# Parameter and constant transfers held back until the first token piece has landed

## The chip, the cores and the metric

The kernel runs on one core of a Trainium2 chip. Its time is device microseconds (us) of the slowest core, here the only one, for one execution. The engines are named as the profile names them: PE (TensorE, with PEld for its weight loads), DVE (VectorE), ACT (ScalarE), POOL (GpSimd) and SP (SyncE), which only issues transfers.

## What is computed

One block of a vision network on an image x of 1 x 96 x 48 x 48, in float32. With C = 96 channels and 2304 pixels (tokens):

```python
x = x + conv(_ln_c(x))                 # layer norm over the channels of each pixel, then attention over channels
t = _to_tokens(x)                      # 2304 tokens of 96
t = t + ffn(_ln_t(t))                  # 4 experts of width 384, the best 2 by gate, gelu between
# conv: qkv = w_qkv x + b -> 2x2 max pool -> 3x3 depthwise convolution -> q, k normalised over the 576 pixels
#       attn = q k^T * temperature (8 heads of 12 channels), four top-k softmaxes (6, 8, 9, 9 kept), times v,
#       gelu, repeated 2x2, w_proj + b_proj
```

## The kernel before

The 2304 pixels are laid out as 20 tiles of up to 120 pixels: five blocks of pooled pixels (`NB` = 5), each in the four phases of the 2x2 pooling (`PH` = 4). The host hands the image over twice: channel-major as `x` (900 KB) and pixel-major as `xt`, from which each tile is one 120 x 96 piece of `xte` on chip. One 97 x 523 table `par` holds the projection weights, biases, convolution taps and scalars and goes to the tile `pars`; one table `const` goes to `cst`, in two parts: the identity matrix for the transposes (columns 0 to 127) and the rest (block masks, thresholds, the centring matrix).

Each engine's program is written by hand, in order, with semaphores between engines; what stands behind a waiting instruction on the same engine waits too.

- SP issues `xt` in four pieces of 4, 4, 6 and 6 tiles (L312; semaphores `xt_in[0]` to `xt_in[3]`), waits for the second piece (L313), and then issues `x` (L314), `w1` (L315), `b1` (L317) and `w2` (L318).
- ACT issues, as the first things in its program, the identity (L392, semaphore `ident_in`), the 96 rows of `pars` (L393), its 97th row (L394, both on `par_in`) and the rest of `cst` (L395, `cst_in`). Its arithmetic follows: normalising tile 1 (L398 as called from L410), copying the transposed block 0 out of PSUM (L403), and so on.
- DVE takes statistics of tiles 0 to 3 when `xt_in[0]` is there (L628), starts their reciprocal square roots, and weaves the statistics of tiles 4 to 7 into them, which wait for `xt_in[1]`. The result `nmr` (L621) releases the normalising of block 0 on DVE (L635), ACT (L398) and POOL (L342).
- POOL, after its part of that, builds three of the diagonal matrices of the convolution (L338), which wait for `ident_in` and `par_in`.
- PE runs 16 matmuls on zeros while it has nothing to do (L994), transposes block 0 (`turn(0)`, L949, needs the identity), waits for `par_in` (L998), projects block 0 to q, k and v (L990), transposes block 1, waits for `cst_in` (L1004), multiplies the centring matrix with the gate's weights (L1005), and goes on with the projections. Later stages are the convolutions (L968, L980), the attention scores, the output projection, and the experts (L936, L937, L940, L1152), which take from about 48 us to the end.

```python
sp.wait_ge(xt_in[1], 16)                                  # L313
sp.dma_start(xs[:, :], x).then_inc(x_in, 16)              # L314
...
pe.wait_ge(ident_in, 16)                                  # L995
turn(0)
idle(2, 0)
pe.wait_ge(par_in, 32)                                    # L998
...
turn(1)
pe.wait_ge(cst_in, 16)                                    # L1004
```

Of the kernel before, what the change touches and what calls it, by code (L numbers as in the profile page):

```python
# [125 lines left out]
def build(nc, x, xt, par, b1, w1, w2, const, scratch, out):  # L126
    ctx = ExitStack()
    with ctx:
# [3 lines left out]
        def sem(name):  # L132
            return ctx.enter_context(nc.semaphore(name))
# [73 lines left out]
        xt_in = [sem(f"xt_in{i}") for i in range(len(XT_PIECES) - 1)]  # L207
# [101 lines left out]
        @block.sync  # L309
        def _(sp):  # L310
            for i, (a, b) in enumerate(zip(XT_PIECES, XT_PIECES[1:])):
                sp.dma_start(xte[:, a * C:b * C], xt[:, a * C:b * C]).then_inc(xt_in[i], 16)  # L312
            sp.wait_ge(xt_in[1], 16)  # L313
            sp.dma_start(xs[:, :], x).then_inc(x_in, 16)  # L314
            sp.dma_start(w1s[0:C, :].rearrange("p (e h) -> p e h", e=E),  # L315
                         w1.rearrange("e d h -> d e h")).then_inc(w1_in, 16)
            sp.dma_start(w1s[C:C1, :], b1).then_inc(w1_in, 16)  # L317
            sp.dma_start(w2s[:, :].rearrange("p (j d) -> p j d", d=C),  # L318
                         w2.rearrange("e (t p) d -> p (e t) d", p=128)).then_inc(w2_in, 16)

            sp.wait_ge(gate_copied, 1)
            sp.dma_start(scratch, gate_t[:, :]).then_inc(gate_out, 16)
            sp.wait_ge(gate_out, 16)
            for c in range(NB):
                rows = scratch[c * PH * E:(c + 1) * PH * E, :].rearrange("a b -> (a b)")
                sp.dma_start(spread_gates(c), rows.unsqueeze(0).broadcast_to([C, E * CH])).then_inc(gb_in[c], 16)
                if c == 0:
                    sp.wait_ge(gb_in[0], 16)
            for c in range(NB):
                sp.wait_ge(acc[c], E + 1)  # L330
                sp.dma_start(out[:, c * CH:(c + 1) * CH], cols(xs, c)).then_inc(out_done, 16)
            sp.wait_ge(out_done, 16 * NB)
# [57 lines left out]
        @block.scalar  # L390
        def _(act):
            act.dma_start(cst[:, 0:K_BLK], const[:, 0:K_BLK]).then_inc(ident_in, 16)  # L392
            act.dma_start(pars[0:C, :], par[0:C, :]).then_inc(par_in, 16)  # L393
            act.dma_start(pars[C:C1, :], par[C:C1, :]).then_inc(par_in, 16)  # L394
            act.dma_start(cst[:, K_BLK:K_END], const[:, K_BLK:K_END]).then_inc(cst_in, 16)  # L395
# [843 lines left out]
```

## Time and profile before

| | us |
|---|---|
| time, median of 3 executions | 136.88 |
| the three | 139.41, 136.88, 135.43 |
| the profiled execution, its time | 135.59 |
| the profiled execution, its span | 133.5 |

A fourth execution is the profiled one. Its span runs from its first to its last instruction; its time holds 2.09 us more, which lie around the span. All times of a row count from the span's start. In the profile, "idle before <- X" gives the time for which an engine had nothing to do ahead of an instruction, and what ended it.

### The profile page before, as it was taken

What the parts mean: (1) busy time and instruction counts of PE and PEld (TensorE: products, weight loads), DVE (VectorE), ACT (ScalarE), POOL (GpSimd) and SP (SyncE); (2) the same over time, 40 slices, a digit from 0 to 9 for tenths busy, and PEclk for the clock granted to TensorE, in tenths of its full rate; (3) what the DMA queues carried; (4) which work ended last, traced back from release to release, by engine and by line L of the source; (5) the groups of instructions that cost most, each with busy time, mean ns of one, the idle gap of its engine ahead of it and who ended that gap; (6) DMA issues with size and microseconds to landing.
All of it is one profiled execution on the core that took longest, in us unless ns stands there. A gap on an engine that the chain in (4) does not pass through costs nothing.

```text
span 133.5 us, 1894 instructions
## 1 busy us (share of the span) xinstructions
PE 126.4 (95%) x607; PEld 92.9 (70%) x608; DVE 111.6 (84%) x317; ACT 80.2 (60%) x121; POOL 31.1 (23%) x50
## 2 busy tenths in 40 slices
PE   6978999999999999999999999999999999999980
PEld 2334554667898778666677888777877877889960
DVE  4899969999787989996877499999995859696992
ACT  2132487966453144778699766776567757848720
POOL 8269619994008210280000000000000000000000
PEclk9999999999999986999999999999999999999999
DMA  3999900000000000000073999301100010001001
GB/s 116 257 263 229 181 0 5 0 0 0 0 2 0 5 2 0 0 0 0 12 170 87 281 251 244 76 0 55 55 5 2 0 55 0 0 0 55 0 5 55
DMA packets 4233, 8.24 MB, mean 62 GB/s; under 512 B 1950, under 2 KB 3310, under 8 KB 4128
## 3 DMA queue, kind: packets, MB, share of 16 engines
q1 hardware_dynamic: 3822, 7.68, 23.2%
q10 hardware_dynamic: 402, 0.45, 1.3%
q8 instruction: 5, 0.08, 0.2%
q14 instruction: 4, 0.03, 0.1%
HBM read 7.17 MB, written 0.96 MB: 61 GB/s over the span
## 4 chain that ended last, share of the span: by engine, by line
PE 83%; DVE 7%; DMA 3%; ACT 2%; issue 2%; SPq 0%; DVEq 0%
PE psum L936 17%; PE psum L940 17%; PE psum L937 17%; PE psum L990 9%; PE psum L968 7%; PE psum L1152 5%; PE psum L980 3%; DMA xte<-xt 3%; PE psum L956 2%; PE psum L949 2%; PE psum L1084 2%; DVE qkc L877 1%; DVE xs L887 1%; PE psum L1032 1%; PE psum L1028 1%
## 5 line engine op out<-in xcount | busy, mean ns | idle before, releaser
L859 DVE TENSOR_TENSOR h_lo<-hf,h_hi 128x960 fp32r<-128x960 f32 (+1 forms) x25 | 27.8, 1116 | 10.3 <-ACT hf L514 9.8
L513 ACT ACTIVATE h_hi<-psum 128x960 fp32r<-128x960 f32 (+1 forms) x25 | 23.5, 941 | 18.7 <-PE psum L940 18.7
L514 ACT ACTIVATE hf<-psum 128x960 f32<-128x960 f32 (+1 forms) x29 | 27.2, 937 | 3.6 <-PE psum L940 3.6
L936 PE MATMUL psum<-xn_hi,w_hi 97*128 97x480 f32 (+1 forms) x60 | 24.3, 405 | 0.0
L940 PE MATMUL psum<-xn_lo,w_hi 97*128 97x480 f32 (+1 forms) x60 | 23.1, 385 | 0.0
L937 PE MATMUL psum<-xn_hi,w_lo 97*128 97x480 f32 (+1 forms) x60 | 23.0, 384 | 0.0
L936 PE MATMUL psum<-h_hi,w_hi 128*96 128x480 f32 (+1 forms) x52 | 19.5, 375 | 0.1
L940 PE MATMUL psum<-h_lo,w_hi 128*96 128x480 f32 (+1 forms) x52 | 19.3, 371 | 0.0
L937 PE MATMUL psum<-h_hi,w_lo 128*96 128x480 f32 (+1 forms) x52 | 19.2, 369 | 0.0
L936 PEld LDWEIGHTS psum<-xn_hi,w_hi 97*128 97x128 f32 x60 | 11.6, 194 | 2.7 <-issue 0.5
L990 PE MATMUL psum<-xn,pars 97*96 97x480 f32 (+1 forms) x30 | 12.4, 554 | 0.9 <-ACT xn L403 0.9
L937 PEld LDWEIGHTS psum<-xn_hi,w_lo 97*128 97x128 f32 x60 | 11.8, 197 | 1.9 <-issue 0.4
L940 PEld LDWEIGHTS psum<-xn_lo,w_hi 97*128 97x128 f32 x60 | 11.7, 195 | 1.9 <-DVE xn_lo L775 0.3
L338 POOL TENSOR_SCALAR diag<-cst,pars 96x96 f32<-96x96 f32 x18 | 12.0, 679 | 0.0
L887 DVE TENSOR_TENSOR xs<-xs,qkc 96x480 f32<-96x480 f32 (+1 forms) x16 | 10.1, 628 | 0.4
L936 PEld LDWEIGHTS psum<-h_hi,w_hi 128*96 128x96 f32 x52 | 8.3, 160 | 2.9 <-issue 0.8
L657 DVE TENSOR_REDUCE pooled<-psum 96x120 f32<-96x480 f32 (+1 forms) x15 | 9.1, 629 | 1.3 <-PE psum L990 1.2
L940 PEld LDWEIGHTS psum<-h_lo,w_hi 128*96 128x96 f32 x52 | 8.4, 161 | 2.5
L937 PEld LDWEIGHTS psum<-h_hi,w_lo 128*96 128x96 f32 x52 | 8.5, 163 | 2.3
L968 PE MATMUL psum<-pooled,diag 96*96 96x288 f32 x36 | 9.1, 405 | 0.0
L990 PEld LDWEIGHTS psum<-xn,pars 97*96 97x96 f32 x30 | 4.6, 163 | 6.4 <-issue 5.7
L877 DVE SCALAR_TENSOR_TENSOR qkc<-psum,pars,gb 96x480 f32<-96x480 f32 x12 | 8.5, 707 | 0.0
(157 smaller groups left out, 188.1 us busy)
## 6 DMA issues: line engine op xcount, KB each, us to landing
gb<-gates SPq DMA_DIRECT2D x4, 720.0 KB, 6.9
xs<-x SPq DMA_DIRECT2D x1, 900.0 KB, 6.7
out<-xs SPq DMA_DIRECT2D x5, 180.0 KB, 2.0
xn<-gates SPq DMA_DIRECT2D x1, 720.0 KB, 13.0
w1s<-w SPq DMA_DIRECT2D x1, 576.0 KB
w2s<-w SPq DMA_DIRECT2D x1, 576.0 KB, 10.5
xte<-xt SPq DMA_DIRECT2D x2, 270.0 KB, 5.6
xte<-xt SPq DMA_DIRECT2D x2, 180.0 KB, 3.5
```

Of the source, the lines that this page charges most:

```text
L338: pool.tensor_scalar(diag[:, i * C:(i + 1) * C], ident[0:C, 0:C], pars[0:C, w:w + 1], None, ALU.mult).then_inc(diag_set, 1)
L513: act.activation(pair_of(h_hi, n), src, ACT.Gelu)
L514: act.activation(pair_of(hf, n), src, ACT.Gelu).then_inc(gelu_done, 1)
L657: dve.tensor_reduce(padded(g)[:, 1 + BR * c:1 + BR * c + rows, 1:1 + POOL], out_of(QKV_BANKS[n % 5], c).rearrange("p y (a b) -> p a b y", ...
L859: dve.tensor_tensor(pair_of(h_lo, n), pair_of(hf, n), pair_of(h_hi, n).bitcast(F32), ALU.subtract).then_inc(h_split, 1)
L877: dve.scalar_tensor_tensor(phases(slot(g), c), out_of(4 + e % 2, c), pars[0:C, P_B2 + e:P_B2 + e + 1], gates_of(c, e), ALU.add, ALU.mult). ...
L887: dve.tensor_tensor(block_of(xs, c), block_of(xs, c), phases(slot(g), c), ALU.add).then_inc(acc[c], 1)
L936: pe.matmul(o, w_h, m_h, start=start, stop=False)
L937: pe.matmul(o, w_l, m_h, start=False, stop=False)
L940: return pe.matmul(o, w_h, m_l, start=False, stop=stop)
L968: ins = pe.matmul(bank((3, 5)[b], cols=HP), diag[:, t * C:(t + 1) * C], tap(K, t, b), start=(t == 0), stop=(t == 8))
L990: pe.matmul(out_of(QKV_BANKS[n % 5], c), pars[0:C1, P_QKV + g * C:P_QKV + (g + 1) * C], block_of(xn, c), start=True, stop=True).then_inc(q ...
```

## The change

ACT waits for the first piece of `xt` between issuing the identity and issuing the two parts of `pars` and the rest of `cst`:

```diff
@@ -390,6 +390,7 @@
         @block.scalar
         def _(act):
             act.dma_start(cst[:, 0:K_BLK], const[:, 0:K_BLK]).then_inc(ident_in, 16)
+            act.wait_ge(xt_in[0], 16)
             act.dma_start(pars[0:C, :], par[0:C, :]).then_inc(par_in, 16)
             act.dma_start(pars[C:C1, :], par[C:C1, :]).then_inc(par_in, 16)
             act.dma_start(cst[:, K_BLK:K_END], const[:, K_BLK:K_END]).then_inc(cst_in, 16)
```

Nothing else differs: the same transfers on the same queues, the same waits of every other engine.

## Rows read from the trace of the kernel before

**Rows 1.** The page, its first part: busy time, share of the span, instructions.

```profile
span 133.5 us, 1894 instructions
PE 126.4 (95%) x607; PEld 92.9 (70%) x608; DVE 111.6 (84%) x317; ACT 80.2 (60%) x121; POOL 31.1 (23%) x50
```

**Rows 2.** Chain that ended last, first 20 us: start us, us, what.

```profile
1.22 4.17 DMA xte<-xt
...
5.41 0.26 DVE stats L628
...
6.73 0.16 DVE rs_nmr L621
...
8.72 2.63 PE psum L990 x6
```

**Rows 3.** Timeline of the first 18 us: start, us, instruction, idle before it.

```profile
0.74 0.40 ACTq L392 DMA_DIRECT2D cst<-consts  x1
1.18 0.45 ACTq L393 DMA_DIRECT2D pars<-par  x1
...
2.26 0.35 ACTq L395 DMA_DIRECT2D cst<-consts  x1
2.64 1.28 ACT L398 ACT_TABLE_LOAD   x1 [2.64 <-issue]
3.56 0.74 DVE L628 BATCH_NORM_STATS2 stats<-xte 120x6 f32<-120x96 f32 x4 [0.93 <-DMA xte<-xt]
...
5.41 0.26 DVE L628 BATCH_NORM_STATS2 stats<-xte 120x6 f32<-120x96 f32 x1 [0.17 <-DMA xte<-xt]
...
6.93 0.47 ACT L398 ACTIVATE xnt<-xte,rs_nmr,rs_r 120x96 f32<-120x96 f32 x1 [3.01 <-DVE rs_nmr L621]
...
7.49 1.55 POOL L338 TENSOR_SCALAR diag<-cst,pars 96x96 f32<-96x96 f32 x3
...
9.98 0.51 POOL L342 TENSOR_SCALAR xnt<-xte,rs_r,rs_nmr 120x96 f32<-120x96 f32 x1 [0.94 <-DVE rs_nmr L621]
...
11.49 0.27 PEld L1005 LDWEIGHTS psum<-pars,cst 96*96 96x96 f32 x2
...
16.03 0.71 PEld L956 LDWEIGHTS psum<-g,xs 96*120 96x120 f32 x6
```

**Rows 4.** Transfers by issue: queue, count, KB each, median us from issue to landing.

```profile
xs<-x SPq DMA_DIRECT2D x1, 900.0 KB, 6.7
...
cst<-consts ACTq DMA_DIRECT2D x1, 178.0 KB, 6.3
cst<-consts ACTq DMA_DIRECT2D x1, 64.0 KB, 3.1
```

**Rows 5.** Transfers, 0 to 3 us, by queue (q1 SP's, q10 ACT's): packets, MB.

```profile
q1 hardware_dynamic: 154, 0.22, 24.6%
q10 hardware_dynamic: 134, 0.06, 8.2%
```

**Rows 6.** Transfers, 3.5 to 4 us, by queue: packets, MB, share of 16 engines.

```profile
q10 hardware_dynamic: 65, 0.13, 93.7%
q1 hardware_dynamic: 20, 0.02, 13.2%
```

**Rows 7.** Transfers, 4.5 to 5 us, by queue.

```profile
q1 hardware_dynamic: 47, 0.11, 103.7%
q10 hardware_dynamic: 2, 0.00, 2.4%
```

**Rows 8.** Transfers, 0 to 4.5 us, ACT's queue.

```profile
q10 hardware_dynamic: 259, 0.27, 22.6%
```

**Rows 9.** Cores: span and mean granted clock of TensorE.

```profile
core 0: 133.5 us, clock 0.987
```

**Rows 10.** Stretches: us, busy time (count) of PE, PEld, DVE, ACT, POOL, PEclk, DMA.

```profile
50.00:51.00 1.00, 1.00 (x4) 0.80 (x4) 1.00 (x6) 0.21 (x1) 0.00 (x0) 0.50 0.00 0
...
53.00:54.00 1.00, 1.00 (x6) 0.84 (x6) 0.97 (x16) 0.97 (x1) 0.00 (x0) 1.00 0.00 0
```

## Prediction

> **What bounds the kernel now.** I read the page first. PE is busy for 95% of the span [rows 1], so time is gained or lost only where PE's first useful work starts, or where PE stands still. The chain of work that ended last, read from its start, says what that first work hangs on [rows 2]: the second piece of tokens lands at 1.22 + 4.17 = 5.39, DVE takes the statistics of tile 4 at 5.41, the roots end in `nmr` at 6.73, and from 8.72 on the chain is PE's, block after block. Whatever DVE gains ahead of 6.73, PE gains; whatever makes PE wait behind 8.72 is lost.
>
> The timeline of the first 18 us then says how tight each transfer is [rows 3]. DVE waits twice for tokens: 0.93 us for piece 0 (released just before 3.56) and 0.17 us for piece 1. No instruction there waits for `pars` or `cst`: the first users are POOL's diagonals at 7.49 (`pars`), PE's projection at 8.72 (`pars`, waiting for ACT's copy) and PE's weight load at 11.49 (the rest of `cst`). The transfers by queue say whose bytes move when [rows 5 to 8], and the transfers by issue say when they have landed [rows 4].
>
> **What can be won: piece 0.** The change is to keep the parameters from competing with the tokens, so the question is whether they do. Until 3.0 us ACT's queue had moved 0.06 MB [rows 5], which is the identity alone (64 KB), and this stays where it is. SP's queue had moved 0.22 MB by then, more than the whole of piece 0 (120 rows of 1536 bytes, 0.18 MB). So no byte of `pars` had moved before the bytes of piece 0 were through: piece 0 gains 0, and the new wait ends where DVE's did, at about 3.56.
>
> **What can be won: piece 1.** Here they do compete. From 3.5 to 4 us ACT's queue moved 0.13 MB and SP's 0.02 MB [rows 6]: `pars` took the engines for about half a microsecond. Piece 1 could land up to about 0.5 us earlier. But DVE waits only 0.17 us for it [rows 3]; before that DVE is busy with the roots of block 0, which need piece 0 alone. So the gain is bounded by 0 and 0.17 us, and I take 0.17, since half a microsecond covers it. `nmr` comes at 6.56, PE's projections start at 8.55, and everything behind shifts along. Pieces 2 and 3 are not waited for in any row, so their earlier landing gives nothing. SP's own wait for piece 1 also ends earlier, so `x`, `w1` and `w2` start up to 0.5 us earlier; `x` landed at 5.41 + 6.7 = 12.1 [rows 3, 4] and is first used at 16.03, so that gives nothing either.
>
> **What it costs: ACT.** Behind the new wait stand three issues, the table load and ACT's share of normalising block 0. The issues move from 1.18 to 3.56, by 2.38 us. They and the table load took from 1.18 to 2.64 + 1.28 = 3.92 [rows 3], 2.74 us, so ACT is free at 6.30. It is needed at 6.93 - 0.17 = 6.76: hidden with 0.46 us to spare (today the cover is the 3.01 us for which ACT idles). If the table load is placed ahead of the wait, the margin is 1.28 us wider. Beyond the margin each late microsecond would go straight into PE's start.
>
> **What it costs: `pars` later.** Its bytes were through by 4.5 us, when ACT's queue had moved 0.27 MB [rows 8], which is the identity's 0.065 and the 97 x 523 x 4 bytes of `par`, 0.203. The identity, through by 3.0, landed at 0.74 + 3.1 = 3.84 [rows 3, 4], 0.84 later; so `pars` landed at an estimated 5.3. From below: nothing is earlier than 5.3 + 2.38 - (the time in which it stood behind the identity, at most 0.84) = 6.8. By plain shift: 7.7. From above: it can stand behind all of pieces 2 and 3, which are 0.55 MB. The engines move about 0.13 MB in half a microsecond [rows 6, 7], so 2.1 us from 4.0 on, then 0.8 us for its own 0.2 MB, then 0.84 to land: 7.8. `x` cannot be ahead of it, being issued later. I take 7.7. PE needs it at 8.55: hidden with 0.85 us. POOL's diagonals would start at 7.7 in place of 7.32 and end at 9.25; POOL's next normalising comes at 9.98 after 0.94 us of idle time [rows 3]: hidden.
>
> **What it costs: the rest of `cst` later.** It landed at 2.26 + 6.3 = 8.56 [rows 3, 4]. From below: unchanged lateness of issue but an emptier queue ahead of it, no earlier than 8.6. By plain shift: 10.94. From above: `x` is issued about when it is, and if all of `x` goes first, its own 0.18 MB (0.7 us) follow `x`'s landing at 12.1: 12.8. PE needs it at 11.49 - 0.17 = 11.32. I take 10.94 or earlier, because the queues took turns in bursts, ACT's from 3.5 to 4 and SP's from 4.5 to 5 [rows 6, 7], and piece 3 still stands ahead of `x` when `cst` is issued. So cost 0, with 0.38 us to spare; at the upper end 12.8 - 11.32 = 1.5 us.
>
> The Trainium skill (DMA: Bandwidth & Descriptors, Queues, rings and completion order) says that each DMA engine goes round the queues that have work for it and empties a whole packet of descriptors from one before it switches. The bursts of [rows 6, 7] agree with it, and by it `cst` would get its turn between piece 3 and `x`. The same page's rules for kernel authors say to issue a transfer early and wait for it late, which speaks against this change; by it the sum is a loss of the size worked out in the first rival below.
>
> **The sum.** Profiled span 133.5 - 0.17 = 133.3, with the 2.09 us around it 135.4, against the profiled 135.59. That execution is the second fastest of the four shown (135.43, 135.59, 136.88, 139.41). Their middle is 136.2, and I predict from it: 136.1. Against the median of three, 136.88, the same 0.17 us is 0.1%. A difference of about 2% (2.7 us) is what a measurement of this kernel can tell from no change.
>
> **Rivals.**
> *A: the rest of `cst` becomes the wait.* At L1004 PE stands in order with everything behind it, so a landing later than 11.32 costs one to one. For it: the plain shift leaves only 0.38 us, and `x` now starts at the same time. Against it: the turns of the queues. Price up to 1.5 us less the 0.17: +1.3, so 137.4. It decides the sign from a landing at 11.49. To be slower by 2% it would have to land after 14.2, which no row supports, or drag the clock down (C).
> *B: piece 1 is no earlier,* since its last bytes may be late for another reason than `pars`. DVE's 0.17 us stays: 136.2, no change at all. For it: only 20 packets of SP's queue were left at 3.5 to 4 [rows 6] and yet it landed at 5.39. Against it: these are just the packets that `pars` held up.
> *C: the clock.* The granted clock was half, 1.2 in place of 2.4 GHz, in a stretch around 50 to 51 us, in which PE started 4 matmuls a microsecond in place of 6 [rows 10]; the mean of 0.987 [rows 9] makes it 0.013 x 133.5 = 1.7 us of full speed lost. It follows PE's thin work at the second layer norm, where the idle gaps are the same before and after. If the stretch falls away by the shifted timing: 134.4. If a second one comes, because PE stands still for long at L998 or L1004: 137.8, and together with A 139.1 or a little more. Against both: 0.17 us is a small shift.
>
> **How the numbers follow.** Forecast (0.17 us gained, nothing newly waited for): 0.47. B: 0.20. A: 0.15. C, one stretch fewer: 0.09; one more: 0.09. The first two are both 136.1 to 136.2, so 136.1 is the prediction. The range goes from 134.4 (C, one fewer) to 138.2 (one more stretch, or A with some spread of the runs, whose median stood 0.7 above their middle); outside are 0.2, mostly executions like the one of 139.41. Faster by over 2% (below 134.1) needs C and a fast set of executions: 0.03. Slower by over 2% (above 139.6) needs A with C: 0.05. Within: 0.92.
>
> **What the changed profile would show.** Right: ACT's issue of `pars` at about 3.6 and the table load ending before 6.4; DVE's statistics at 3.56 as before, and those of tile 4 with no idle time for tokens, at about 5.24; `nmr` at about 6.56; PE's first projection at about 8.55, still released by ACT's copy; the weight load of L1005 straight behind the transposes of block 1. Wrong: DVE released by piece 0 well before 3.56 (then `pars` did compete with it, and the gain is larger); a `DMA pars` or `DMA cst` as releaser of PE, POOL or DVE (A); ACT's L398 released by its own queue; another length of the half-clock stretch (C).

## The result, and the profile after

Over 22 executions of each kernel the median is 138.37 us after the change (135.06 to 148.09) and 135.46 before (133.93 to 139.47): 2.9 us, or 2.1%, more. The ratio of the undisturbed executions is 1.0097, with a 95% interval of 1.005 to 1.0143. That ratio leaves out executions with much time at half clock, of which the changed kernel had more (the last row of the table), so below executions are also compared at equal mean granted clock of TensorE.

| mean granted clock | before (77 executions, beside the runs below) | after (22 executions) |
|---|---|---|
| 0.993 or more | 12: 133.75 to 134.24 | 4: 135.06 to 136.87 |
| 0.980 to 0.992 | 34: 134.84 to 135.79 | 4: 136.70 to 137.30 |
| below 0.980 | 31: 136.62 to 140.22 | 14: 138.21 to 148.09 |

At equal clock the changed kernel takes 0.8 to 3.1 us more in the first row and 0.9 to 2.5 in the second, and it is less often at a high clock: 8 of 22 executions at 0.980 or more, before 46 of 77.

The profiled execution took 137.30 us. Its page, first part, and its row of the cores (span, mean granted clock); the line numbers from L393 on are one higher than before, and in some of the later runs by one or two more:

```profile
span 135.2 us, 1894 instructions
PE 126.2 (93%) x607; PEld 91.9 (68%) x608; DVE 112.0 (83%) x317; ACT 80.0 (59%) x121; POOL 31.0 (23%) x50
```

```profile
core 0: 135.2 us, clock 0.982
```

PE is as long busy as before, and the span is 1.7 us longer [rows 1]. The chain that ended last, first 20 us (start us, us, what):

```profile
0.74 2.82 DMA xte<-xt
...
3.59 0.34 ACTq L394
...
3.95 6.28 DMA pars<-par
...
10.28 4.35 PE psum L991 x6
```

Before, this stretch of the chain ran through the second piece of tokens and DVE's roots to a projection at 8.72 [rows 2]. Now it runs through ACT's late issue and 6.28 us of a transfer of `pars`. The timeline of the same stretch (start, us, instruction, idle before it):

```profile
3.59 0.34 ACTq L394 DMA_DIRECT2D pars<-par  x1
3.59 0.74 DVE L629 BATCH_NORM_STATS2 stats<-xte 120x6 f32<-120x96 f32 x4 [0.96 <-DMA xte<-xt]
...
3.95 0.54 ACTq L395 DMA_DIRECT2D pars<-par  x1
4.22 0.32 SPq L314 DMA_DIRECT2D xs<-x  x1
...
4.53 0.39 ACTq L396 DMA_DIRECT2D cst<-consts  x1
...
4.95 1.28 ACT L399 ACT_TABLE_LOAD   x1 [4.95 <-issue]
...
5.19 0.25 DVE L629 BATCH_NORM_STATS2 stats<-xte 120x6 f32<-120x96 f32 x1
...
6.50 0.16 DVE L622 SCALAR_TENSOR_TENSOR rs_nmr<-mv,rs_r 120x4 f32<-120x4 f32 x1
6.70 0.47 ACT L399 ACTIVATE xnt<-xte,rs_nmr,rs_r 120x96 f32<-120x96 f32 x1 [0.47 <-DVE rs_nmr L622]
...
10.28 4.35 PE L991 MATMUL psum<-xn,pars 97*96 97x480 f32 x6 [2.11 <-DMA pars<-par]
10.40 1.51 POOL L338 TENSOR_SCALAR diag<-cst,pars 96x96 f32<-96x96 f32 x3 [3.13 <-DMA pars<-par]
```

Everything up to `nmr` is there 0.23 us earlier than before (6.50 against 6.73 [rows 2]), and the wait for piece 1 is gone. Then PE stands still for 2.11 us and POOL for 3.13, both for `pars`. SP issues `x` at 4.22 in place of 5.41, between ACT's issues: piece 1 landed that much earlier. The transfers by issue say how long `x` and the rest of `cst` took (KB, us from issue to landing):

```profile
xs<-x SPq DMA_DIRECT2D x1, 900.0 KB, 8.7
...
cst<-consts ACTq DMA_DIRECT2D x1, 178.0 KB, 8.8
```

`cst` landed at 4.53 + 8.8 = 13.3 (8.56 before [rows 3, 4]). What moves beside ACT's transfers is in the transfers by queue (q1 SP's, q10 ACT's; packets, MB), here from 6 to 7.5 us:

```profile
DMA packets 62, 0.31 MB, mean 206 GB/s; under 512 B 8, under 2 KB 8, under 8 KB 36
...
q1 hardware_dynamic: 33, 0.26, 61.9%
q10 hardware_dynamic: 29, 0.05, 13.5%
```

and from 7.5 to 8 us:

```profile
DMA packets 14, 0.13 MB, mean 254 GB/s; under 512 B 0, under 2 KB 0, under 8 KB 1
...
q1 hardware_dynamic: 13, 0.12, 114.1%
q10 hardware_dynamic: 1, 0.00, 1.6%
```

Packets over 8 KB can only be rows of `x` (9600 bytes). From 6 to 7.5 us there are 26 of them; counted over all engines together the two queues moved nearly packet for packet, and five times the bytes were SP's. This share does not last. From 7.5 to 9 us, with `cst` issued at 4.53 and still to come, nearly everything that moved was `x`:

```profile
q1 hardware_dynamic: 37, 0.36, 94.5%
q10 hardware_dynamic: 7, 0.01, 5.3%
```

The clock, by stretches (us, busy time and count of PE, PEld, DVE, ACT, POOL, then PEclk, DMA share, GB/s):

```profile
8.00:10.00 2.00, 0.17 (x1) 0.00 (x0) 2.00 (x17) 0.67 (x2) 0.00 (x0) 1.00 0.93 235
...
11.00:12.00 1.00, 1.00 (x2) 0.28 (x1) 0.37 (x1) 0.00 (x0) 1.00 (x3) 0.50 1.03 230
12.00:14.00 2.00, 2.00 (x4) 0.77 (x3) 1.90 (x17) 0.00 (x0) 2.00 (x5) 0.50 1.17 219
...
50.00:51.00 1.00, 0.85 (x7) 0.72 (x8) 0.96 (x4) 0.39 (x2) 0.46 (x1) 1.00 0.03 8
```

PE is nearly idle from 8 to 10 us, and from 11 to 14 us it has the half clock, 1.2 GHz: the six matmuls of the projection take 4.35 us in place of 2.63 [rows 2]. The stretch at 50 us, which the execution before had [rows 10], is not there. With the estimate of 1.7 us for one such stretch, the books of the two profiled executions are: projection 10.28 - 8.72 = 1.56 us later, 4.35 - 2.63 = 1.72 us longer, and one stretch at 50 us, 1.7 us, fewer: a loss of 1.6, against 1.7 measured.

### The profile page after: what moved, and what is told of

Read it like the earlier page. It is cut to its first block, busy times and chain, and to the rows that moved or that the text cites. A ratio compares the mean times of both kernels' runs of the same rounds, so it can differ in the third digit from the quotient of the medians.

```text
span 135.2 us, 1894 instructions
## 1 busy us (share of the span) xinstructions
PE 126.2 (93%) x607; PEld 91.9 (68%) x608; DVE 112.0 (83%) x317; ACT 80.0 (59%) x121; POOL 31.0 (23%) x50
## 4 chain that ended last, share of the span: by engine, by line
PE 82%; DMA 7%; DVE 5%; ACT 2%; issue 2%; ACTq 0%; DVEq 0%
PE psum L937 17%; PE psum L941 16%; PE psum L938 16%; PE psum L991 10%; PE psum L969 6%; PE psum L1153 5%; DMA pars<-par 5%; PE psum L981 3%; PE psum L957 2%; DMA xte<-xt 2%; PE psum L1085 2%; DVE qkc L878 1%; PE psum L950 1%; DVE xs L888 1%; PE psum L1033 1%
## 5 line engine op out<-in xcount | busy, mean ns | idle before, releaser
L937 PE MATMUL psum<-xn_hi,w_hi 97*128 97x480 f32 (+1 forms) x60 | 23.6, 394 | 0.0
L941 PE MATMUL psum<-xn_lo,w_hi 97*128 97x480 f32 (+1 forms) x60 | 22.5, 374 | 0.0
L938 PE MATMUL psum<-xn_hi,w_lo 97*128 97x480 f32 (+1 forms) x60 | 22.3, 372 | 0.0
L991 PE MATMUL psum<-xn,pars 97*96 97x480 f32 (+1 forms) x30 | 14.1, 617 | 2.7 <-DMA pars<-par 2.1
L937 PEld LDWEIGHTS psum<-xn_hi,w_hi 97*128 97x128 f32 x60 | 11.3, 188 | 2.8 <-issue 0.5
L941 PEld LDWEIGHTS psum<-xn_lo,w_hi 97*128 97x128 f32 x60 | 11.3, 188 | 1.8 <-DVE xn_lo L776 0.3
## 6 DMA issues: line engine op xcount, KB each, us to landing
xn<-gates SPq DMA_DIRECT2D x1, 720.0 KB, 13.1
```

Source lines behind the costliest of these rows:

```text
L937: pe.matmul(o, w_h, m_h, start=start, stop=False)
L938: pe.matmul(o, w_l, m_h, start=False, stop=False)
L941: return pe.matmul(o, w_h, m_l, start=False, stop=stop)
L991: pe.matmul(out_of(QKV_BANKS[n % 5], c), pars[0:C1, P_QKV + g * C:P_QKV + (g + 1) * C], block_of(xn, c), start=True, stop=True).then_inc(q ...
```

## The experiments

All edits are against the changed kernel unless said otherwise.

**The single row of the parameters ahead of the wait (e1_row_first).**

```diff
+            act.dma_start(pars[C:C1, :], par[C:C1, :]).then_inc(par_in, 16)
             act.wait_ge(xt_in[0], 16)
             act.dma_start(pars[0:C, :], par[0:C, :]).then_inc(par_in, 16)
-            act.dma_start(pars[C:C1, :], par[C:C1, :]).then_inc(par_in, 16)
```

> The 2 KB row of the parameter table is issued ahead of ACT's new wait; the 96 other rows and the rest of the constants stay behind it. Theory R (the single row, which runs on one DMA engine behind the long rows of x, is what lands last): the parameters' semaphore is full at about 8.1 us, when the next to last engine was done in the changed kernel, PE's first projection starts at about 8.5, no stretch at half clock near 11 us, and the time is that of the kernel before less 0.2, within 0.5 us. Theory Q (all of the late parameter transfer shares its engines with the long rows of x): PE's first projection still starts at 9.5 to 10.5, and the time stays 1 to 3 us above the kernel before.

Measured: median 137.73 of 6 (before beside it 136.90), ratio 1.01 (0.9962 to 1.0239). Six executions don't tell this ratio from no change; at equal clock they took 135.58 at 0.993 and 135.19 and 136.45 at 0.980 to 0.987, the first and the last 0.7 to 1.8 us above the kernel before. Neither theory is whole. PE's timeline:

```profile
8.64 2.63 PE L991 MATMUL psum<-xn,pars 97*96 97x480 f32 x6 [0.31 <-ACT xn L404]
...
13.15 0.33 PE L1006 MATMUL psum<-pars,cst 96*96 96x4 f32 x2 [1.47 <-DMA cst<-consts]
```

The wait for `pars` is gone, as R expects: the projection starts at 8.64, released by ACT's copy. But in the profiled execution (136.45) the time did not come back, because PE now waits 1.47 us for the rest of `cst`, which landed at about 13.1, as in the changed kernel. There that second wait lies hidden behind the first. The 13.1 is that of a few late parts: in the trace 13 of the 16 steps in which the semaphore of `cst` rose were through by 8.37, and the other three came at 12.17, 12.95 and 13.11. SP's issue of `x` was 0.3 us later here (4.53), which this run doesn't part from the row.

**`x` held until the parameters are there (e2_x_after_pars).**

```diff
             sp.wait_ge(xt_in[1], 16)
+            sp.wait_ge(par_in, 32)
             sp.dma_start(xs[:, :], x).then_inc(x_in, 16)
```

> The changed kernel, with SP also waiting for the parameters before it issues x, so that no row of x is under way beside them. Theories R and Q both: parameters landed by 7.0 to 7.8 us, PE's first projection at about 8.5 and released by ACT's copy, time at or up to 0.3 us under the kernel before. Theory L (the loss is the late issue itself, 2.4 us later, whatever x does): the parameters land at 8.5 to 10 and PE still waits for them by 0.5 us or more.

Measured: median 134.97 of 12, ratio 0.9988 (0.9926 to 1.005). At a clock of 0.993 or more, 133.78 to 133.90; before, 133.75 to 134.24. From the timeline:

```profile
7.91 0.32 SPq L315 DMA_DIRECT2D xs<-x  x1
...
8.57 0.61 PE L992 MATMUL psum<-xn,pars 97*96 97x480 f32 x1 [0.31 <-ACT xn L405]
```

The issues of ACT are as late as in the changed kernel (`pars` at 3.67), and the whole loss is gone. Theory L, the late issue by itself, falls. A gain like the 0.17 us of the prediction is not told from nothing by this interval. SP's wait also holds `w1`, `b1` and `w2`, which it issues behind `x`; in the changed kernel none of their rows had moved by 8.5 us, so it is `x` that counts here.

**Only the rest of the constants held back (e3_cst_only).** Edit against the kernel before:

```diff
             act.dma_start(pars[0:C, :], par[0:C, :]).then_inc(par_in, 16)
             act.dma_start(pars[C:C1, :], par[C:C1, :]).then_inc(par_in, 16)
+            act.wait_ge(xt_in[0], 16)
             act.dma_start(cst[:, K_BLK:K_END], const[:, K_BLK:K_END]).then_inc(cst_in, 16)
```

> The wait is put behind both transfers of the parameters, so only the rest of the constants is held back. Theories R, Q and L: no wait for parameters, PE's first projection at about 8.6 to 8.7 (the parameters compete with piece 1 as before, so its 0.2 us are not gained). The constants are issued at about 3.6; if they get in ahead of x they land near 9 and cost nothing; if they go behind it they land at 12 to 13, PE waits for them at its weight load (11.3 to 11.5 before) by 0.5 to 1.5 us, and the time is 0.5 to 1.5 above the kernel before, or 2 to 3 if TensorE's clock falls to half behind that wait.

Measured: median 138.12 of 6, ratio 1.0187 (1.007 to 1.0304), all six at a mean clock of 0.972 or less. The projection started at 8.49, no engine waited for a late transfer, and at equal clock its times are those of the kernel before (136.8 to 137.0 at 0.971 to 0.972, where that one had 136.6 to 137.2). This alone could not tell bad luck with the clock from an effect; the last run does.

**PE kept busy while it waits (e4_fill).**

```diff
             turn(0)
-            idle(2, 0)
+            idle(11, 0)
             pe.wait_ge(par_in, 32)
```

> The changed kernel with 11 matmuls on zeros in place of 2 between the transposes of block 0 and the wait for the parameters (nothing that the outputs use changes), so that PE is busy until about 9.7 us. Theory C (of the loss, the wait is about 1.7 us, and a part comes on top because PE stands still and its clock falls to half for 3.4 us): no half-clock stretch at 11 us, the span 1 to 1.7 us shorter than that of the changed kernel in executions in which that one has such a stretch, and fewer executions above 139 us. If the clock has no share, the times stay those of the changed kernel: a middle near 138.4.

Measured: median 137.61 of 6, ratio 1.016 (1.0032 to 1.0287). PE's stretches:

```profile
8.00:10.00 2.00, 2.00 (x11) 0.78 (x8) 2.00 (x18) 0.68 (x2) 0.00 (x0) 1.00 0.93 223
11.00:14.00 3.00, 2.63 (x8) 1.16 (x9) 1.47 (x13) 0.00 (x0) 2.51 (x6) 1.00 1.08 212
```

and its projection:

```profile
11.37 2.66 PE L991 MATMUL psum<-xn,pars 97*96 97x480 f32 x6 [1.16 <-DMA pars<-par]
```

With the filler the clock stays up at 11 us and the six matmuls take 2.66 again. `pars` came still later here, at about 11.3. Two executions at full clock took 136.12 and 136.52, 1.9 to 2.8 us above the kernel before at full clock (133.75 to 134.24 at 1.0): this is the wait by itself, longer here than in the changed kernel's profile. The middle fell by less than expected, and six executions are few for it.

**`x` held only until piece 2 (e7_x_after_p2).**

```diff
             sp.wait_ge(xt_in[1], 16)
+            sp.wait_ge(xt_in[2], 16)
             sp.dma_start(xs[:, :], x).then_inc(x_in, 16)
```

> The changed kernel, with SP also waiting for piece 2 of the tokens before it issues x (about 6.3 us in place of 4.2). Theory E (the early start of x is what fills the engines ahead of ACT's late transfers; holding x by 2 us is enough): parameters landed by 7.8 to 8.3, the rest of the constants by 8.5 to 10, no wait of PE for either, and at equal granted clock the time of the kernel before or 0.1 to 0.2 less. Theory L (the 2.4 us of late issue are the loss): parameters at 8.5 or later, constants at 11 or later, PE waits for one of them.

Measured: median 135.43 of 12, ratio 1.0015 (0.9978 to 1.0051). `x` was issued at 6.84, `cst` landed at 4.61 + 4.7 = 9.3:

```profile
cst<-consts ACTq DMA_DIRECT2D x1, 178.0 KB, 4.7
```

and PE's projection at 8.79 waited 0.31 us at most. Some 2.6 us of delay for `x` are enough, as E expects; its gain over the kernel before did not show.

**`x` in short rows (e8_x_short_rows), and the same in the kernel before (e9_before_x_short).** In both, with the two waits for `x_in` raised to 16 * NB:

```diff
-            sp.dma_start(xs[:, :], x).then_inc(x_in, 16)
+            for c in range(NB):
+                sp.dma_start(cols(xs, c), x[:, c * CH:(c + 1) * CH]).then_inc(x_in, 16)
```

> The changed kernel with x brought in by five transfers of 1920 bytes a row in place of one of 9600; the issue of the first stays at about 4.2 us. Theory S (ACT's queue gets one packet for one packet of x, so the length of x's rows sets how long it waits): parameters landed at 7.5 to 8.5, constants at 9 to 10.5, the wait of PE gone or under 0.3 us, time at equal clock within 0.3 us of the kernel before. Theory N (only the number of bytes of x ahead of them counts, not the rows): parameters and constants land as in the changed kernel, at 10 and 13, and PE waits by 1.5 us or more.

> The kernel before with the same five short transfers of x, to tell what these do by themselves. Both theories: first projection at 8.7, no new wait, time at equal clock within 0.2 us of the kernel before; if short rows slow the loading as a whole, x lands later than 12.1 but well before its first use at 16.0.

Measured: 136.78 of 12, ratio 1.0031 (0.9976 to 1.0087), and in the kernel before 135.33 of 10, ratio 0.9992 (0.9931 to 1.0053). The changed kernel with short rows, its timeline,

```profile
4.49 2.19 SPq L315 DMA_DIRECT2D xs<-x  x5
...
8.59 0.63 PE L992 MATMUL psum<-xn,pars 97*96 97x480 f32 x1 [0.31 <-DMA pars<-par]
```

its row of `cst` in the transfers by issue (landing at 4.62 + 5.6 = 10.2),

```profile
cst<-consts ACTq DMA_DIRECT2D x1, 178.0 KB, 5.6
```

and the two queues from 6 to 7.5 us:

```profile
q10 hardware_dynamic: 127, 0.20, 54.1%
q1 hardware_dynamic: 111, 0.19, 51.3%
```

`x` starts early, its bytes are the same, only its rows are a fifth as long. ACT's queue again moved about a packet for a packet, but now that is half the bytes: 0.20 MB in place of 0.05 in the same 1.5 us. The parameters are there when PE wants them and `cst` comes 3 us earlier. Theory N falls, and S has the landings right; its "one packet for one packet" is a count over all engines in this stretch, and with the long rows it did not hold beyond 7.5 us. Short rows come here with five transfers in place of one, and no run parts the two. The later issue of the last four is not what held `x` back: all five were issued by 6.68, and of their 480 rows 123 had moved by 8 us. At a clock of 0.980 to 0.992 its times are 134.89 to 135.37 (before: 134.84 to 135.79); the higher median comes from seven of twelve executions at lower clocks, which lie where the kernel before has them. Short rows by themselves change nothing that was measured.

**A filler ahead of the second layer norm (e10_fill_ln2, e11_before_fill, e12_after_fill, e13_cst_only_fill).** The same edit in four kernels: the changed one with `x` held until the parameters are there, the kernel before, the changed one, and the one that holds only the rest of `cst`:

```diff
             x_scores(4)
-            idle(2, 5)
+            idle(6, 5)
             pe.wait_ge(go_done, 3)
```

> The changed kernel with x held until the parameters are there (as in an earlier run), and 6 matmuls on zeros in place of 2 between the attention and the output projection at about 44 us, ahead of the second layer norm (nothing that the outputs use changes). Theory C (the half-clock stretches that most executions of all these kernels have begin where PE works thinly around 43 to 49 us): the stretches become rarer or shorter, at a price of 0.4 to 0.8 us for the delay; the middle of the times falls by 0.5 to 2 us against the kernel before. If they do not hang on these 0.9 us of PE: the same spread of times, 0.4 to 0.8 us higher throughout.

> The kernel before with 6 matmuls on zeros in place of 2 ahead of the second layer norm, and nothing else. If the gain of the held-x kernel with the same filler (134.03) was the filler's alone: 134.0 to 134.3, mean clock 0.994 or more in nearly all executions. If holding parameters, constants and x had a part in it: 134.5 or more, or half-clock stretches remain.

> The changed kernel with the same filler, so that the stretches behind the second layer norm, which come and go in both kernels, are out of the comparison, and what the change itself does at the start is left. Theory W (the wait for parameters and constants, 1.3 to 2.8 us, and no more): 135.3 to 136.9, clock 0.994 or more. Theory W+C (the wait also drops the clock at about 11 us in part of the executions): a part of the executions at 0.98 to 0.987 and another 1.7 us, so a middle of 136.5 to 138.5. If the loss was an accident of the clock at the second layer norm: 134.0 to 134.4, like the kernel before with the filler.

> Only the rest of the constants held back, with the same filler. Its six executions without the filler lay at 136.8 to 139.4, all at a mean clock of 0.972 or less. If that was the clock at the second layer norm: 133.9 to 134.3, within 0.2 of the kernel before with the filler. If holding the constants costs something at the start: 135 or more.

| kernel with the filler | median | at 0.993 or more | at 0.980 to 0.992 | below |
|---|---|---|---|---|
| `x` held (e10) | 134.03 of 8 | 7: 133.99 to 134.16 | 1: 136.08 | 0 |
| before (e11) | 134.19 of 11 | 6: 133.96 to 134.19 | 5: 135.78 to 136.00 | 0 |
| changed (e12) | 137.80 of 14 | 6: 134.90 to 136.56 | 5: 137.78 to 138.86 | 3: 140.40 to 143.69 |
| only `cst` held (e13) | 135.05 of 12 | 5: 133.90 to 134.23 | 6: 134.27 to 136.07 | 1: 137.22 |

The ratios to the kernel before without the filler are 0.9914 (0.9884 to 0.9944), 1.0001 (0.9937 to 1.0066), 1.0046 (0.9992 to 1.01) and 0.9984 (0.9932 to 1.0036). The filler takes away nearly all executions below 0.980, which were 31 of 77 in the kernel before, at a price that is not seen at full clock (134.0 against 133.8 to 134.2). What remains is cleaner, and in it the change stands out: 134.90 to 136.56 against 133.96 to 134.19 at full clock, 0.7 to 2.6 us, and a median 3.6 us higher. In the profiled execution of the changed kernel with the filler PE waited 3.30 us for `pars`,

```profile
11.64 4.35 PE L991 MATMUL psum<-xn,pars 97*96 97x480 f32 x6 [3.30 <-DMA pars<-par]
```

and the clock fell behind that wait, as it did without the filler (by stretches):

```profile
12.50:15.50 3.00, 3.00 (x5) 1.06 (x4) 2.40 (x18) 0.00 (x0) 3.00 (x7) 0.50 1.20 235
```

Theory W+C has it right. Holding only `cst` costs nothing at equal clock, so the loss is not in that part by itself. That the kernel with `x` held had one execution of eight with a half-clock stretch and the kernel before five of eleven may be chance, so the branch of e11's expectation that gives the held transfers a part is not ruled out; at full clock they are alike, and the low median of both goes with the filler. By the median these two lie below both kernels; at full clock neither is faster than the kernel before.

## Why the prediction was wrong

**Step by step.** Piece 0 gains nothing: right, DVE starts at 3.59. Piece 1: right in its effect (tile 4 at 5.19 with no wait, 5.24 forecast; `nmr` at 6.50, 6.56 forecast), wrong in its landing. I gave it about 0.5 us, and SP's issue of `x`, which waits for it, came 1.19 us earlier (4.22 for 5.41). ACT: right, issues from 3.59, table load over at 6.23 (6.30 forecast), 0.47 us to spare (0.46 forecast).

**The step that failed** is `pars`: "From above ... `x` cannot be ahead of it, being issued later", with 7.7 taken and 7.8 as the bound. It landed at 3.95 + 6.28 = 10.23. Issued later on another queue is not behind: from 6 us on, rows of `x` moved between those of `pars`, packets of 9600 bytes beside packets of 2112 (`par` has 528 columns, not 523). The trace has the last three rows of `pars` at 7.20, 7.90 and 8.64 us, with time for a row of `x`, some 0.6 us each, in between, and holding `x` back (e2, e7) took the wait away with ACT's issues as late as ever. I had the two queues and their turns in view, and worked out bytes ahead of `pars` in SP's queue, without those that come beside it. The 0.85 us that should have hidden the step was overrun by 1.7 us.

**The wait that I did name** (A, `cst` behind `x`, up to 12.8) was right in its kind: `cst` landed at 13.3, and with `pars` out of the way it cost 1.47 us (e1), against 1.5 as the bound. I gave it 0.15, and gave the turns of the queues as the reason against. The Trainium skill (DMA: Bandwidth & Descriptors, Queues, rings and completion order) has the engine drain a packet of descriptors, some 9 to 17, before it switches; I concluded from it that `cst` would have its turn between piece 3 and `x`. It did not: from 7.5 to 9 us `x` had 37 packets to ACT's 7. Whether an engine emptied one queue's packet of descriptors before it switched is not shown either way, since these counts are sums over all engines. The same page's advice to issue early and wait late, which I cited as speaking against the change, agrees with the result (138.37 against 135.46), though lateness alone cost nothing: e2 and e7 issue as late and lose nothing.

**The clock** (C) was a rival of 0.09 with "PE stands still for long at L998" as its condition. That condition came with the wait: PE idled 2.11 us and had the half clock from 11 to 14 us, 1.72 us more; with PE kept busy (e4) the stretch was not there. So the change costs the wait in its executions at full clock, and in the profiled one another 1.7 us behind it. "136.1" missed the median by 2.3 us, and by luck not by more: it stood on a middle of 136.2 from four executions, where 22 gave 135.46, so against its own baseline the forecast was 0.1 less and 2.9 more was measured. How much of the median's 2.9 is the wait and how much the clock is not parted; the range's upper end had A or a second stretch, and not a wait for `pars` with a stretch.

**What stays open.** Which parts of a transfer fall behind, and why those. By 8.5 us ACT's queue had moved 0.27 MB,

```profile
q10 hardware_dynamic: 257, 0.27, 11.8%
```

and the semaphore of `pars` had risen for the last time but one at 8.08. What was missing was little: one row, moved at 8.64, and the last step of the semaphore, whose own packet came at 9.37 and which was seen at 10.24. Two more profiled executions had it at 11.3 (e4) and 11.6 (e12), there with rows of `pars` moving until 9.6 and 10.5. With the single row ahead of the wait (e1) the wait was gone, but no run held that row alone back, and in all three traces more than one row was late. The Trainium skill (same page and section) says that a transfer's semaphore is raised only after every earlier write of that DMA engine, across its queues; rows of `x` would then hold it up. Such a hold-up could lie in the 0.59 us between the last row (over at 8.78) and the semaphore's packet; from the packet to the step it was 0.87, no longer than before the change (1.16 or more, from packets through by 4.49 to the last step at 5.65). No run here isolates it.

## What to carry to other kernels

Holding a transfer back to clear the way for another also lets everything that waits for that other one start sooner: list what is issued next (here `x`, 1.2 us earlier) and put it beside the transfers that were held. Where short rows on one queue meet long rows on another, the order of issue does not bound when the short ones have landed: allow for long rows in between, and for the last few rows to come 2 us behind the others. Either hold the long ones (e2, e7) or cut their rows (e8). When a wait is long enough for PE to stand still, price the clock behind it too, and compare executions at equal granted clock before crediting or blaming an edit.

## What the runs showed of the hardware that was not expected

With rows of 2112 and 1424 bytes on one queue and of 9600 on another, 29 packets of ACT's to 33 of SP's moved 0.05 and 0.26 MB from 6 to 7.5 us, and 7 to 37 moved 0.01 and 0.36 MB from 7.5 to 9 us. With the long rows cut to 1920 bytes, 127 to 111 moved 0.20 and 0.19 MB from 6 to 7.5 us. A transfer counts as landed with its last part: that of `pars` came 2.16 us behind the last but one, and three of the sixteen of `cst` in e1 came 3.8 us and more behind the others.

The times of one and the same kernel fall on steps, 133.8 to 134.2, 134.8 to 135.8, 136.6 and up to 140.2 in the kernel before, which go with its mean granted clock. Four more matmuls on zeros at 44 us left none of 11 executions below 0.980 (31 of 77 without them) and lowered the median by 1.3 us. From 44 to 47 us PE had been busy for 2.61 of 3 us:

```profile
44.00:47.00 3.00, 2.61 (x17) 2.03 (x18) 2.72 (x21) 0.41 (x2) 0.45 (x2) 1.00 0.01 3
```

With the filler it is busy throughout, in the kernel with `x` held,

```profile
44.00:47.00 3.00, 3.00 (x19) 2.06 (x20) 2.67 (x20) 0.47 (x1) 0.45 (x2) 1.00 0.02 5
```

and in the kernel before with the filler, in an execution that still had a stretch:

```profile
44.00:47.00 3.00, 3.00 (x9) 1.32 (x9) 2.65 (x19) 0.47 (x1) 0.45 (x1) 0.51 0.01 3
```

PE's busy time is 3.00 in both, and only the clock and the count tell them apart: 19 matmuls started in the one and 9 in the other. So the filler makes the stretches rarer, and why five of the eleven executions still lay at 0.984 to 0.985 is not shown.
